# Second pass in pieces of 2,048 pixels, with the 1x1 convolution on four 64x64 quarters of TensorE's array

### What is the reference?

```python
def cosine_attention(x):
    B, C, H, W = x.shape
    f = x.reshape(B, C, H * W)
    colsum = f.sum(axis=2)
    score = jnp.einsum('bcn,bc->bn', f, colsum)
    norm = jnp.maximum(jnp.linalg.norm(score, axis=1, keepdims=True), EPS)
    return (score / norm).reshape(B, H, W)

def _L0_conv_ref(x, pw_w, pw_b):
    s = cosine_attention(x)
    y = jnp.einsum('bchw,oc->bohw', x, pw_w) + pw_b[None, :, None, None]
    s_ = cosine_attention(y)
    raise_sp = jax.nn.softmax(s_ - s, axis=0)
    att_score = jax.nn.sigmoid(s_ * (1.0 + raise_sp))[:, None, :, :]
    return y * att_score

x = x + _L0_conv_ref(_gn(x), L0_conv_pw_w, L0_conv_pw_b)
```

### What does the change do?

The pieces become 2,048 pixels long, with two slots instead of four, the same memory. A load or store moves one pair with 8 KB runs, where it moved two pairs with 4 KB runs. A pair is worked in two steps of 1,024 pixels. In each step the two images of the pair are multiplied by themselves, on 64x64 quarters of the array: the first 512 pixels on the two diagonal quarters (one "straight" bank), the other 512 on the two off-diagonal quarters, whose results land with the images' partitions swapped (the "crossed" bank, one of two in turn). ScalarE takes the straight bank out in one instruction and the crossed bank in two of 64 partitions each. The last matmul of a step's gate waits until ScalarE has emptied the straight bank. The scores of the following piece are summed one pair at a time, in eight of a piece's 16 steps. One add covers 2,048 pixels. The gate's buffers are shared.

```diff
-    PIECE = 1024
+    PIECE = 2048
+    STEP = 1024
+    STEPS = PIECE // STEP
...
-    SLOTS = 4
+    SLOTS = 2
+    PER = SLOTS * PAIRS * STEPS
...
+    Y_OUTS = 3
...
-    SCORES_AFTER = {0: range(0, 4), 1: range(4, 8)}
-    ROWS_AFTER, EXP_AFTER, TANH_AFTER = 1, 4, 6
-    TURN_AFTER, SOFTMAX_AFTER, GATE_AFTER = 1, 3, 5
+    SCORES_AFTER = {2 + p: p for p in range(PAIRS)}
+    ROWS_AFTER, EXP_AFTER, TANH_AFTER = 10, 13, 15
+    TURN_AFTER, SOFTMAX_AFTER, GATE_AFTER = 10, 12, 14
...
-        y_ps = [banks[:, 5 + k, :] for k in range(HALVES)]
+        straight_ps = banks[:, 5, :]
+        crossed_ps = [banks[:, b, :] for b in (6, 0)]
...
-            def conv(i, u, p):
-
-                n = u * PAIRS + p
+            def conv(i, u, p, v):
+
+                n = (u * PAIRS + p) * STEPS + v
+                if isinstance(i, int) and i == 0 and n < EARLY_Y:
+                    at_least(pe, y_ready, (n - 1) * Y_OUTS + 1)
                 for k in range(HALVES):
-
-                    at_least(pe, y_ready, i * (SLOTS * PAIRS * HALVES) + (n - 1) * HALVES + k + 1)
-                    nc.tensor.matmul(y_ps[k], conv_w[:, p, :], x_of(i, u, p)[:, k * BANK:(k + 1) * BANK],
-                                     start=True, stop=True).then_inc(conv_done, 1)
...
+                    first = v * STEP + k * BANK
+                    for h in range(2):
+                        rows = slice(h * C, (h + 1) * C)
+                        if k == 0:
+                            sums = straight_ps[rows, :]
+                        else:
+                            sums = crossed_ps[n % 2][(1 - h) * C:(2 - h) * C, :]
+                        last = nc.tensor.matmul(sums, conv_w[rows, p, rows],
+                                                x_of(i, u, p)[rows, first:first + BANK], start=True, stop=True)
+                    last.then_inc(conv_done, 1)
...
-                        at_least(pe, gated, i * (SLOTS * PAIRS) + n - 1)
-                        for j in range(QUADS):
-                            last = nc.tensor.matmul(gate_ps[n % 2][:, j * PART:(j + 1) * PART], select[:, j, p, :],
+                        at_least(pe, gated, i * PER + n - 1)
+                        for k in range(HALVES):
+                            if k == HALVES - 1:
+
+                                at_least(pe, y_ready, i * (PER * Y_OUTS) + n * Y_OUTS + 1)
+                            last = nc.tensor.matmul(gate_ps[n % 2][:, k * PART:(k + 1) * PART],
+                                                    select[:, v * HALVES + k, p, :],
                                                     gate_rows[:, u % 2, :], start=True, stop=True)
...
+                at = slice(k * BANK, (k + 1) * BANK)
+                if k == 0:
+                    nc.scalar.activation(y_sb[:, n % Y_SLOTS, at], straight_ps, ACT.Identity,
+                                         bias=conv_b[:, p:p + 1], scale=1.0).then_inc(y_ready, 1)
+                    return
+                for h in range(2):
+                    rows, lanes = slice(h * C, (h + 1) * C), slice((1 - h) * C, (2 - h) * C)
+                    nc.scalar.activation(y_sb[rows, n % Y_SLOTS, at], crossed_ps[n % 2][lanes, :], ACT.Identity,
+                                         bias=conv_b_swapped[lanes, p:p + 1], scale=1.0).then_inc(y_ready, 1)
...
+                    for t in range(PAIRS * STEPS):
+                        gate(t)
+                        if t % STEPS == STEPS - 1:
+                            add(t // STEPS)
```

More of the change, by code:

```diff
@@ L159, in build_kernel @@
         conv_b = sb("conv_b", [P, PAIRS])
+        conv_b_swapped = sb("conv_b_swapped", [P, PAIRS])
         sw = sb("sw", [P, 2, PAIRS])
@@ L186, in build_kernel @@
         unused_col = sb("unused_col", [P, 1])
[L187 to L197, removed]
+        score_rows = gatweighed([PART])
+        gate4k = score_rows[:, 0:PB * B].rearrange("q (i r) -> q i r", i=PB)
+        scores = gatweighed([PB, 2 * B])
+        weighed = gatweighed([PB, B])
+        z_sb = gatweighed([PB])
+        rz_sb = gatweighed([PB])
+        gate_parts = gatweighed([PB, B]).rearrange("q i r -> q (i r)").bitcast(F16).rearrange(
             "q (i r) -> q i r", i=PB)
-        gate_rows = gate_sb([2, PB * B]).rearrange("q k r -> q (k r)").bitcast(F16).rearrange(
+        gate_rows = gatweighed([2, PB * B]).rearrange("q k r -> q (k r)").bitcast(F16).rearrange(
             "q (k r) -> q k r", k=2)
-        extra_x = tiles_in[:, :, :, :].rearrange("q u e n -> q (u e) n")
+        extra_x = tiles_in[:, :, :, :].rearrange("q u e n -> q u (e n)")
         def x_slot(i, u, p):
@@ L213, in x_slot, with x_of @@
             return (u - 1) % SLOTS
-        def x_of(i, u, pairs):
-            slot = x_slot(i, u, pairs if isinstance(pairs, int) else pairs.start)
-            return extra_x[:, pairs, :] if slot is None else piece_x[:, slot, pairs, :]
+        def x_of(i, u, p):
+            slot = x_slot(i, u, p)
+            return extra_x[:, p, :] if slot is None else piece_x[:, slot, p, :]
         banks = ctx.enter_context(nc.psum_tensor("banks", [P, 8, BANK], F32))
@@ L223, in build_kernel @@
         scores_ps = banks[:, 7, 0:PART]
-        resident_banks = [banks[:, b, :] for b in (2, 3)]
-        resident_ps = [banks[:, 2 + r // 2, r % 2 * PART:(r % 2 + 1) * PART] for r in range(SLOTS)]
+        resident_ps = [banks[:, 2 + r, :] for r in range(SLOTS)]
         unused_ps = banks[:, 6:8, :].rearrange("q a n -> q (a n)")
         unused_rows_ps = banks[:, 1, 0:PART]
-        y_ps = [banks[:, 5 + k, :] for k in range(HALVES)]
+        straight_ps = banks[:, 5, :]
+        crossed_ps = [banks[:, b, :] for b in (6, 0)]
         gate_ps = [banks[:, 1 + 2 * g:3 + 2 * g, :].rearrange("q a n -> q (a n)") for g in range(2)]
@@ L242, in build_kernel @@
         dve_coef = sem("dve_coef")
-        piece_loaded = [sem(f"piece_loaded{i}") for i in range(SLOTS)]
-        group_stored = [[sem(f"group_stored{i}_{g}") for g in range(STORES)] for i in range(SLOTS)]
+        pair_loaded = [[sem(f"pair_loaded{i}_{p}") for p in range(PAIRS)] for i in range(SLOTS)]
+        pair_stored = [[sem(f"pair_stored{i}_{p}") for p in range(PAIRS)] for i in range(SLOTS)]
         resident_loaded = sem("resident_loaded")
@@ L312, in store_pieces @@
                 for u in range(SLOTS):
[L313 to L318, removed]
+                    for p in range(PAIRS):
+                        at_least(sp, added, i * (SLOTS * PAIRS) + (u * PAIRS + p + 1))
+                        sp.dma_start(out_rows[:, p, bass.ds(i * (SLOTS * PIECE) + u * PIECE, PIECE)],
+                                     x_of(i, u, p)).then_inc(pair_stored[u][p], DMA)
             load_first_tiles()
@@ L338, in _ @@
             for u in range(SLOTS):
-                for g in range(STORES):
-                    sp.wait_ge(group_stored[u][g], (PIECES // SLOTS) * DMA)
+                for p in range(PAIRS):
+                    sp.wait_ge(pair_stored[u][p], (PIECES // SLOTS) * DMA)
         @block.gpsimd
@@ L371, in _, with load_pair @@
                 gather_tile(t)
-            def load_group(i, u, g):
-                pairs = slice(g * STORE_PAIRS, (g + 1) * STORE_PAIRS)
+            def load_pair(i, u, p):
                 first = i * (SLOTS * PIECE) + u * PIECE
-                pool.dma_start(x_of(i, u, pairs),
-                               x_rows[:, pairs, bass.ds(first, PIECE)]).then_inc(piece_loaded[u % SLOTS], DMA)
+                pool.dma_start(x_of(i, u, p), x_rows[:, p, bass.ds(first, PIECE)]).then_inc(
+                    pair_loaded[u % SLOTS][p], DMA)
             def load_pieces(i, last):
                 for u in range(SLOTS):
-                    for g in range(STORES):
-                        stored_u, group = (u, g - 1) if g > 0 else ((u - 1) % SLOTS, STORES - 1)
-                        of_before = g == 0 and u == 0
+                    for turn in range(PAIRS):
+                        stored_u, p = (u, turn - 1) if turn > 0 else ((u - 1) % SLOTS, PAIRS - 1)
+                        of_before = turn == 0 and u == 0
                         first = isinstance(i, int) and i == 0
@@ L394, in load_pieces @@
                                 following = SLOTS + 1
[L396 to L400, removed]
+                        pool.wait_ge(pair_stored[stored_u][p], i * DMA + (0 if of_before else DMA))
+                        if first and stored_u + following == 2 * SLOTS and p < EXTRA_PAIRS:
+                            pool.wait_ge(pair_loaded[0][p], DMA)
+                        load_pair(i, stored_u - (SLOTS if of_before else 0) + following, p)
             pool.wait_ge(tile_turned, TILES)
-            for g in range(EXTRA_GROUPS):
-                load_group(1, 0, g)
+            for p in range(EXTRA_PAIRS):
+                load_pair(1, 0, p)
             load_pieces(0, False)
@@ L497, in resident_scores @@
                                          start=False, stop=False, skip_group_check=True)
```

(122 more changed lines are left out.)

58 lines of the change are left out of this document (22 added, 36 removed).

### Where does the old version spend its time?

One profiled execution on the slowest core, in us unless ns is written; L12 is line 12 of the kernel. 1 busy time (PEld: TensorE's weight loads), 2 busy tenths in 40 slices (PEclk: granted clock), 3 DMA queues, 4 the chain that ended last, 5 costly groups with the idle time before them and its releaser, 6 DMA issues.

```text
span 2141.1 us, 58208 instructions
## 1 busy us (share of the span) xinstructions
PE 1917.8 (90%) x23632; PEld 1164.3 (54%) x23632; DVE 1892.7 (88%) x1920; ACT 875.2 (41%) x1467; POOL 612.7 (29%) x725
## 2 busy tenths in 40 slices
PE   5877777877777889999999999999999999999997
PEld 5776766767677544444444444444444444444443
DVE  5877877878778599999999999999999999999998
ACT  0110101101102265555555555555555555555554
POOL 4765666666666111111111111111111111111100
PEclk9999999999999999999999999999999999999999
DMA  9999999999999389899999999999999999999985
GB/s 323 399 395 372 391 384 389 388 391 393 393 406 356 150 308 389 326 383 387 381 388 384 386 385 381 389 380 387 385 388 384 388 382 386 390 382 384 392 333 216
DMA packets 209270, 791.94 MB, mean 370 GB/s; under 512 B 16384, under 2 KB 16384, under 8 KB 209024
## 3 DMA queue, kind: packets, MB, share of 16 engines
q0 software_dynamic: 133248, 499.17, 62.7%
q1 hardware_dynamic: 75904, 290.97, 34.0%
HBM read 521.63 MB, written 268.44 MB: 369 GB/s over the span
## 4 chain that ended last, share of the span: by engine, by line
PE 45%; DVE 21%; DMA 15%; issue 10%; POOL 5%; ACT 2%; DVEq 1%; SPq 0%
PE banks L569 25%; PE banks L582 10%; DMA tiles_in<-in_x,run_of_row 10%; DVE turned_or_y L973 7%; PE banks L601 7%; DVE turned_or_y L759 6%; DVE piece_x L979 5%; DMA turned_or_y<-in_x,run_of_row 4%; POOL tiles_in L364 3%; PE banks L425 2%; ACT turned_or_y L710 2%; POOL turned_or_y L364 1%; DVE turned_or_y L957 1%; DMA turned_or_y<-in_x 1%; DVE turned_or_y L950 1%
## 5 line engine op out<-in xcount | busy, mean ns | idle before, releaser
L569 PE MATMUL banks<-piece_x,conv_w 128*128 128x512 f32 x2024 | 966.1, 600 | 0.0
L710 ACT ACTIVATE turned_or_y<-banks,conv_b 128x512 f32<-128x512 f32 x1024 | 703.5, 687 | 503.0 <-PE banks L569 489.9
L425 PE MATMUL banks<-turned_or_y 128*64 128x65 f32 x15360 | 524.8, 229 | 182.2 <-DVE turned_or_y L759 142.5
L973 DVE TENSOR_TENSOR turned_or_y<-turned_or_y,banks 128x1024 f32<-128x1024 f32 x512 | 613.6, 1208 | 54.7 <-ACT turned_or_y L710 53.8
L979 DVE TENSOR_TENSOR piece_x<-turned_or_y,piece_x 128x1024 f32<-128x1024 f32 x506 | 609.5, 1215 | 0.0
L425 PEld LDWEIGHTS banks<-turned_or_y 128*64 128x64 f32 x15360 | 492.8, 143 | 214.1 <-DVE turned_or_y L759 159.4
L759 DVE STREAM_TRANSPOSE turned_or_y<-tiles_in 128x2048 f32<-128x2048 f32 x180 | 415.1, 2308 | 123.1 <-DMA tiles_in<-in_x,run_of_row 60.2
L569 PEld LDWEIGHTS banks<-piece_x,conv_w 128*128 128x128 f32 x2024 | 343.6, 190 | 298.3 <-issue 176.2
L376 POOL DMA_DIRECT2D piece_x<-in_x x237 | 166.4, 702 | 1185.2 <-DMA out<-piece_x 1152.7
L364 POOL DMA_INDIRECT tiles_in<-in_x,run_of_row x354 | 331.8, 937 | 202.4 <-DVE turned_or_y L759 136.4
L601 PEld LDWEIGHTS banks<-turned_or_y,grams_or_select 128*128 128x128 f16 x2048 | 194.3, 98 | 348.7 <-issue 251.0
(11 more groups left out here) (106 smaller groups left out, 278.0 us busy)
## 6 DMA issues: line engine op xcount, KB each, us to landing
out<-piece_x SPq DMA_DIRECT2D x253, 1024.0 KB, 9.0
piece_x<-in_x POOLq DMA_DIRECT2D x237, 1024.0 KB, 9.7
piece_x<-in_x SPq DMA_DIRECT2D x8, 2048.0 KB
tiles_in<-in_x,run_of_row POOLq DMA_INDIRECT x354
tiles_in<-in_x SPq DMA_DIRECT2D x12, 256.0 KB, 5.8
tiles_in<-in_x POOLq DMA_DIRECT2D x3, 1024.0 KB, 7.4
out<-tiles_in SPq DMA_DIRECT2D x3, 1024.0 KB, 8.9
turned_or_y<-in_x,run_of_row POOLq DMA_INDIRECT x118
```

The costliest lines, as they stand in the source:

```text
L425: done = nc.tensor.matmul(gram_ps[h][d * C:(d + 1) * C, :], block[:, 0:C], block, start=first and j == 0, stop=last and j == BLOCKS // 2 - ...
L569: nc.tensor.matmul(y_ps[k], conv_w[:, p, :], x_of(i, u, p)[:, k * BANK:(k + 1) * BANK], start=True, stop=True).then_inc(conv_done, 1)
L710: nc.scalar.activation(y_sb[:, n % Y_SLOTS, k * BANK:(k + 1) * BANK], y_ps[k], ACT.Identity, bias=conv_b[:, p:p + 1], scale=1.0).then_inc( ...
L973: tt(y_sb[:, n % Y_SLOTS, :], y_sb[:, n % Y_SLOTS, :], gate_ps[n % 2], ALU.mult).then_inc(gated, 1)
```

### How long did it take before?

| what | value |
|---|---|
| time, median of 3 | 2144.66 us (2144.64 to 2147.21) |
| profiled execution, its own time | 2142.82 us |
| its span in the profile | 2141.1 us |
| TensorE (PE) busy | 1917.8 us, 90% |
| VectorE (DVE) busy | 1892.7 us, 88% |
| ScalarE (ACT) busy | 875.2 us, 41% |
| bytes moved | 791.94 MB, mean 370 GB/s |

### What was expected?

It took a chain through ScalarE to bind eight score steps (24.8 us) and VectorE the other eight (22.2); less some 2 us of overlap, about 45 us a piece against 43.6, 32 pieces: 2182 us, range 2110 to 2230.

### What happened to the run time?

Slower: a run takes 6.4% more time than it did.

The changed kernel takes 2283.61 us (median of 4, 2282.63 to 2287.44) against 2145.93 us for the kernel before (median of 4, the three of the table among them): a ratio of 1.0637, with a 95% interval of 1.0607 to 1.0666. It is slower by 138 us.

What follows compares the result with a forecast made beforehand.

Steps and rivals of the forecast that it cites:

- The direction: Whole kernel: slower by over 0.2%, chance 0.65; within 0.2%, 0.08; faster by over 0.2%, 0.27.
- the two kinds of steps: In a piece's 16 steps: eight with scores at 3.1 us each, eight bound by VectorE; the two stretches add.
- a chain through ScalarE: In each step: TensorE's last gate matmul waits for the straight bank's eviction; conv start through half the gate, some 2.05 us.
- that overlap gives back some 2 us: Between a piece's two stretches: TensorE runs one or two steps ahead of VectorE, taking some 2 us off their sum.
- the score steps 24.8 us: Eight steps of a piece: one pair's scores, about 0.95 us, come on top of the chain; 3.1 us a step.
- the others 22.2: Other eight steps of a piece, VectorE binds: eight multiplies of 1.17 us, four adds of about 2.2, softmax and gate about 4.
- The extra 0.1 or 0.2 us for changing the tiling: In each score step on TensorE: 0.1 or 0.2 us more, beside one pair's scores of about 0.95.
- the 4 us for twice the pixels: VectorE's softmax and gate work in a piece of 2,048 pixels: about 4 us, against some 2.4 in a piece before.
- the single straight bank: In each step's gate: one bank only, so TensorE waits until ScalarE empties it, an eviction of 0.69 us.
- The way to the other side: Faster case, chance 0.27 for over 0.2%: scores and evictions hide behind VectorE's about 40 us a piece; about 2045 us.
- That longer transfers bring nothing: In loads and stores: longer runs gain nothing where transfers aren't waited for.

### Why was the prediction wrong?

The main cause of the loss is the row of eight score steps in the long pieces. Each is a chain of conv, eviction, half a gate and the scores of one pair, and takes 3.18 us; VectorE has less work in it than that and stands idle for 6.33 us of the 25.45. The softmax and the gate then follow in the other eight steps, where VectorE is full, 21.74 of 22.52 us. The two halves add up to 47.97 us for 2,048 pixels, where two short pieces took 43.58; 32 times the 4.39 us between them is 140 us, against the 138 lost.

Without the long pieces, or without the chain, nearly all of the loss goes. With only the quarters, in the short pieces of before, the kernel took 2161.36 us; with long pieces and quarters, but the scores moved ahead of the wait for ScalarE, 2167.69 us. With the conv put back on the whole array in the long pieces it still took 2271.85 us: there TensorE's own stream makes a score step 3.34 us long. What was not run is a kernel with the scores spread over all 16 steps: that it is the row of eight, and not another part of the long pieces, rests on the windows and on the added VectorE work.

**The direction and the two kinds of steps were right.** The prediction said that a chain through ScalarE would take the place of TensorE's stream, that eight score steps would be bound by it and the other eight by VectorE, and that the two add. The windows show this, and six added VectorE operations a piece show it by cause: 3 us for all of them in the score steps, 96 us in the others.

**The step that failed is "that overlap gives back some 2 us".** The prediction gave the score steps 24.8 us and the others 22.2, 47.0 us in all, and took 2 us off because TensorE can run a step or two ahead of VectorE. The measured halves are 25.45 and 22.52 us, and nothing comes off. Two windows side by side add up by themselves; what shows that nothing overlaps is that the score steps take eight full steps of 3.18 us, and that VectorE does only their own multiplies and adds in them and brings no work from the other half. Those 2 us are 64 us over 32 pieces.

**The rest of the miss is size.** The halves came out 0.97 us longer than forecast, 31 us over 32 pieces, mostly in the score step, sized at 3.1 us and measured at 3.18: its chain up to the scores took 2.18 us, not 2.05. The extra 0.1 or 0.2 us for changing the tiling had no row behind it; the runs show about 0.1 (last section). The prediction's own sum, 45 us a piece, makes 2190 us, and it gives no term for the 8 us between that and its 2182. From 2190, the 64 and 31 us lead to 2285; measured were 2283.61. Two readings are off without changing the sum: the three parts of the chain add up to 2.00 us, not 2.05, and the rows of before leave VectorE about 2.0 us a piece for softmax and gate, not 2.4; the 4 us for twice the pixels, with which it went on, is what the changed kernel shows (4.1).

**Why nothing comes off is settled only in part.** At the turn from piece to piece TensorE stood still for 3.3 us, since the gate rows came from VectorE's own backlog, and the conv behind it took up to 1.99 us instead of 1.09, at a granted clock of 0.55 in the piece of the last section. Making those rows two steps earlier removed the stop and brought only 21 us of the 64; TensorE then waited for VectorE's multiplies instead, 69.8 us of 600 where it had been 16.1. In the code the gate has two buffers, so TensorE's gate of a step waits for VectorE's multiply two steps before. Which buffer ends the lead first was not tried.

**The forecast rested on the wrong blame for half of it.** It led with the single straight bank. In the long pieces the wait for that bank does cost: the same instructions with the scores ahead of it saved 116 us. But the whole array, without that bank, has score steps of 3.34 us, no better; and the quarters alone in the short pieces cost only 17 us. The bank explains why the faster conv didn't help in the long pieces; it doesn't make the kernel slower by itself.

**The way to the other side** had the scores and evictions hide behind VectorE, at about 2045 us. With the scores moved ahead, VectorE still was busy for only 40.68 of 44.37 us a piece, and no run came below the kernel before. That doesn't close the way. In that kernel the stop of 3.3 us at the turn was still there, and in seven of its pieces the first conv of the score steps took 1.77 to 1.89 us up to the scores instead of 1.02. Over 32 pieces that is 24 to 28 us, by an estimate in which VectorE follows; the kernel was 22 us slower than the one before. Scores ahead and gate rows earlier in one kernel was not run. Nor was it tried whether the transfers set a floor near 2145 us: their share was 0.99 and 1.00 in that kernel and 1.01 before, though no row puts more than 0.4 us in 600 of TensorE's or VectorE's waits down to them.

**That longer transfers bring nothing** held: the cost of a byte didn't fall (last section).

### What carries over to other kernels?

When two engines are both near full, look at when each is full, not at its share. A burst of work on one engine costs little as long as the other can live on what lies ready, as with the two bursts of 1.9 us in the kernel before; a row of eight such steps added up with the other engine's own work. The longer piece made that row longer, and the buffers between the engines did not grow. In a sum over stages, an overlap needs a row that shows it; and work that doesn't need a wait's result belongs ahead of that wait in an in-order stream.

### What did the runs show of the hardware?

The conv's matmuls on the four quarters overlapped: the four took 1.02 us up to the gate, where the two on the whole array needed 1.72. ScalarE's eviction of 64 partitions took 683 ns and that of 128 took 686, for the same 512 columns, so the swapped bank in two halves costs twice:

```profile
L728 ACT ACTIVATE turned_or_y<-banks,conv_b_swapped 64x512 f32<-64x512 f32 x400 | 273.1, 683 | 10.1
...
L723 ACT ACTIVATE turned_or_y<-banks,conv_b 128x512 f32<-128x512 f32 x200 | 137.2, 686 | 152.9 <-PE banks L571 147.3 <-DVE piece_x L999 2.1
```

Where TensorE changed its tiling behind a matmul, that took about 0.1 us: half a gate took 0.32 us up to the scores, while a whole gate followed by a conv in the same tiling took 0.44 in the kernel with the conv on the whole array, so 0.22 a half.

After the stop of 3.29 us at the turn, the windows of the changed kernel show the granted clock at about half, so at or near 1.2 of 2.4 GHz, and in the timeline the first gate after the stop and the conv behind it, which took 1.98 us where others take 1.09:

```profile
1613.60:1616.20 2.60, 2.60 (x10) 0.46 (x10) 2.57 (x2) 0.00 (x0) 0.53 (x1) 0.55 0.86 277
```

```profile
1613.57 0.80 PE L606 MATMUL banks<-turned_or_y,grams_or_select 128*128 128x512 f16 x2 [3.29 <-DVE turned_or_y L979]
...
1614.30 1.98 PE L571 MATMUL banks<-piece_x,conv_w 64*64 64x512 f32 x8
```

At twelve turns of this kernel between 1,400 and 2,000 us the conv behind such a stop took 1.41 to 1.99 us; on the whole array, behind stops of 2.50 to 2.62 us, it was slow at eight of 13 turns only.

Transfers with runs of 8 KB carried 349 GB/s at a share of 0.94, those with 4 KB, in the kernel before, 385 GB/s at 1.01: 371 and 381 GB/s for a full share, so the longer runs made no byte cheaper here.
